# ScalarE's order around two global factors, the place of two low-rank products, and two V products ahead of the last transposes

### What is the reference?

```python
x = x + 0.5 * ffn(layernorm(x))        # stage f1
x = x + attn(layernorm(x))             # K, Q, V projections with rank-8 LoRA, 16 heads, softmax, output projection
x = x + 0.5 * ffn(layernorm(x))        # stage f2

def ffn(x):
    gf = global_net(x.mean(axis=1))    # 1024 -> 512 -> 256 -> 1, gelu, sigmoid: the global factor
    out = x
    for _ in range(3):
        tf = coupling_net(out)         # 1024 -> 1024 -> 512 -> 256 -> 1, gelu, sigmoid
        coupling = 0.1 + adaptive_range * (0.7 * gf + 0.3 * tf - 0.5) * 2.0
        out = out + coupling * twist(out)
    return out
```

### What does the change do?

The evictions of the net in hand (`l2`, `l3`, `l4`) come ahead of other ScalarE steps that were placed before them, in the start of both FFNs; `low 2` and `low 3` move forward into the V products before them; `TAIL` gives two more V products to the gap ahead of `th` (the transposes of the last net on TensorE), with their evictions (`LATE`) behind `he`; the last four `n2ap` (normalization of f1's result) move behind three and ten more steps of the middle stage. The number of products is unchanged; `FIRST`, from which the K=9 products are made in groups of four, goes from 35 to 37.

```diff
@@ mid_order
                 yield "mv", b, i
+                if half and b and i == 3:
+                    yield "low", 2
     for b in (2, 3):
-        yield "low", b
         for p in range(CH):
             yield "mk", b, p
...
             yield "mv", b, i
+            if b == 2 and i == 4:
+                yield "low", 3
@@ 
-TAIL = {8: (1, 1, 1, 1, 2, 2, 2, 2, 2), 9: (1, 1, 2, 2, 3, 11), 10: (1, 1, 1)}
+TAIL = {8: (1, 1, 1, 1, 2, 2, 2, 2, 2), 9: (1, 1, 2, 2, 3, 13), 10: (1, 1, 1)}
+LATE = 2
@@ scalar_turn
+        if t == NSL + 1:
+            gaps[8] = gaps[8][:-LATE]
...
                 yield from [("he", 0), ("he", 1)]
+                if f == "f1":
+                    yield from list(tail_fill(NSL + 1))[-1][-LATE:]
...
-            if f == "f1" and 0 <= t - 4 < NSL:
+            if f == "f1" and 0 <= t - 4 < NSL - 2:
                 yield from [("n2ap", 2 * t - 8), ("n2ap", 2 * t - 7)]
@@ scalar_order, f1
-        yield from net(0, 0, ([("ap", 9)], [("ap", 10)], [("g", 2, 0, 0)]))
-        yield from [("ap", 11), ("g", 2, 0, 1), ("v", 2, 0), ("ap", 12), ("ap", 13)]
-        yield from net(1, 0, ([("ap", 14)], [("v", 2, 1)], [("ap", 15)]))
+        yield from net(0, 0, ([], [("ap", 9), ("ap", 10)], [("g", 2, 0, 0)]))
+        yield from [("ap", 11), ("g", 2, 0, 1), ("v", 2, 0)]
+        yield from net(1, 0, ([], [("v", 2, 1), ("ap", 12)], [("ap", 13), ("ap", 14), ("ap", 15)]))
...
-        yield from [*net(2, 1), ("g", 4, 0, 0), ("g", 3, 1, 0), ("g", 3, 1, 1), ("g", 4, 0, 1)]
-        yield from [*net(1, 2), ("v", 4, 0), ("v", 4, 1), ("n2ap", 0), ("n2ap", 1)]
+        yield from [*net(2, 1), ("g", 4, 0, 0)]
+        yield from net(1, 2, ([], [("v", 4, 0)], []))
+        yield from [("g", 3, 1, 0), ("g", 3, 1, 1), ("v", 4, 1), ("g", 4, 0, 1), ("n2ap", 0), ("n2ap", 1)]
@@ scalar_order, f2
-        yield from [*net(0, 1), ("g", 1, 1, 0), ("g", 1, 1, 1), ("g", 2, 0, 1), ("v", 2, 0), ("v", 2, 1)]
+        yield from net(0, 1, ([], [("v", 2, 0)], []))
+        yield from [("v", 2, 1), ("g", 1, 1, 0), ("g", 1, 1, 1), ("g", 2, 0, 1)]
@@ scalar_order, end of f1
-        yield from list(mid_order())[len(HEAD):]
+        rest = list(mid_order())[len(HEAD):]
+        yield from [*rest[:3], ("n2ap", 12), ("n2ap", 13), *rest[3:10], ("n2ap", 14), ("n2ap", 15), *rest[10:]]
```

### Where does the old version spend its time?

The page is one execution under the profiler, slowest core; times in us unless marked ns, Lnnn a source line. Parts: engine busy times, 40 slices in busy tenths (PEclk is TensorE's granted clock), DMA queues, the critical chain, the costliest instruction groups (busy, mean ns, idle before and its releaser), DMA issues.

```text
span 1407.9 us, 23499 instructions; the slowest of 8 cores (1380.7 to 1407.9 us)
## 1 busy us (share of the span) xinstructions
PE 1249.6 (89%) x7938; PEld 579.2 (41%) x7938; DVE 754.6 (54%) x1453; ACT 900.3 (64%) x1169; POOL 114.4 (8%) x125
## 2 busy tenths in 40 slices
PE   4878799999978999888899999999999988899984
PEld 2445456654333334222223332333323344666652
DVE  3554877765332201355556556666666643566773
ACT  2545455554243222999999999999999343465544
POOL 3100000112010000000100001000000100011011
PEclk9979888888988999999999999999999999999997
DMA  9994367774570000400101131113111554266542
GB/s 192 214 152 81 75 121 121 150 132 98 86 164 16 1 0 1 150 1 1 45 24 53 38 68 39 39 38 68 38 39 38 105 140 71 51 149 147 121 120 106
DMA packets 178275, 115.88 MB, mean 82 GB/s; under 512 B 144096, under 2 KB 158176, under 8 KB 177648
## 3 DMA queue, kind: packets, MB, share of 16 engines
q1 hardware_dynamic: 152016, 58.23, 20.8%
q0 software_dynamic: 26144, 56.15, 17.6%
HBM read 68.79 MB, written 25.17 MB: 67 GB/s over the span
## 4 chain that ended last, share of the span: by engine, by line
PE 54%; ACT 23%; issue 9%; DVE 5%; DMA 5%; DVEq 2%; SPq 1%; ACTq 0%; POOL 0%; POOLq 0%
ACT PT L1362 19%; PE PS L577 11%; PE PS L617 10%; PE PS L1113 8%; PE PS L1310 4%; PE PS L1271 4%; PE PS L1329 4%; PE PS L1126 3%; PE PS L628 3%; DMA f2hT<-f2hb 2%; PE PS L1337 2%; PE PS L1138 1%; DVEq L795 1%; DVE st L794 1%; DMA f1hT<-f1hb 1%
## 5 line engine op out<-in xcount | busy, mean ns | idle before, releaser
L1362 ACT ACTIVATE PT<-PS,biasP 128x1024 bf16<-128x1024 f32 x512 | 520.1, 1159 | 16.0 <-PE PS L1310 15.9
L1310 PE MATMUL PS<-Q,K 64*128 64x512 bf16 x1024 | 200.7, 382 | 43.1 <-ACT PT L1362 39.8
L1329 PE MATMUL PS<-PT,vals 128*64 128x512 bf16 x1024 | 208.7, 404 | 0.6 <-ACT PT L1362 0.6
L1310 PEld LDWEIGHTS PS<-Q,K 64*128 64x128 bf16 x1024 | 57.4, 92 | 176.0 <-issue 175.8
L1373 DVE RECIPROCAL rec<-rec 64x512 f32<-64x512 f32 x32 | 107.1, 3345 | 3.3 <-issue 0.5
L617 PE MATMUL PS<-f1hT,wcn 128*128 128x256 bf16 x768 | 103.3, 302 | 4.0 <-DMA f1hT<-f1hb 2.1
L1329 PEld LDWEIGHTS PS<-PT,vals 128*64 128x64 bf16 x1024 | 56.1, 106 | 116.9 <-issue 116.9
L577 PE MATMUL PS<-f1wcn,XT 128*128 128x512 bf16 x384 | 103.2, 415 | 0.0
L1337 PE MATMUL PS<-PT,ones_c 128*32 128x512 bf16 x1024 | 102.4, 390 | 0.0
L577 PE MATMUL PS<-f2wcn,XT 128*128 128x512 bf16 x384 | 93.1, 384 | 4.3 <-ACT f2uv L736 4.3
L617 PE MATMUL PS<-f2hT,wcn 128*128 128x256 bf16 x768 | 90.9, 278 | 4.8 <-DMA f2hT<-f2hb 4.6
(11 more groups left out here) (223 smaller groups left out, 1556.7 us busy)
## 6 DMA issues: line engine op xcount, KB each, us to landing
f1xl<-xs POOLq DMA_DIRECT2D x22, 512.0 KB, 7.2
x1d<-f1xl POOLq DMA_DIRECT2D x16, 512.0 KB, 7.8
xr<-x1d SPq DMA_DIRECT2D x16, 512.0 KB, 3.5
x2d<-xr SPq DMA_DIRECT2D x16, 512.0 KB, 3.3
f2xl<-x2d POOLq DMA_DIRECT2D x16, 512.0 KB, 5.1
y<-f2xl POOLq DMA_DIRECT2D x16, 512.0 KB, 4.0
wpf<-Wpj SPq DMA_DIRECT2D x4, 1024.0 KB, 11.0
f1wcn<-cw POOLq DMA_DIRECT2D x2, 1024.0 KB, 17.1
```

Of the source, the lines that this page charges most:

```text
L1310: mm = pe.matmul(PS[0:128, s0 + 512 * h:s0 + 512 * h + QBL], KB[kt // 4][64 * h:64 * h + 64, ko:ko + 128], QB[qb][64 * h:64 * h + 64, p * ...
L1329: pe.matmul(PS[64 * h:64 * h + 64, o:o + QBL], vals[:, v:v + 64], PT[(g - 2) % 4][:, h * QBL:(h + 1) * QBL], start=(kt == 0), stop=(kt == ...
L1362: act.activation(PT[g % 4][:], PS[0:128, s0:s0 + 1024], AF.Exp, bias=biasP[:, p:p + 1], scale=0.125).then_inc(sem("t_exp"), 1)
```

### How fast was the old version?

| | |
|---|---|
| time, median of 3 | 1409.34 us |
| lowest | 1408.86 us |
| the profiled execution: time / span of its slowest core | 1409.44 / 1407.9 us |
| spans of the eight cores | 1380.7 to 1407.9 us |
| PE / ACT / DVE busy, share of the span | 89% / 64% / 54% |
| chain that ended last: PE / ACT / issue / DVE / DMA | 54 / 23 / 9 / 5 / 5% |

### What was predicted before the run?

TensorE was taken to bound the kernel, waiting only because ScalarE's order put a waiting step ahead of an eviction. Waits removed less waits added, 2 + 1.5 + 3 + 10 + 3 - 2 = 17.5 us, gave 1392 us, range 1381 to 1403.

### Faster or slower?

The edit saved 2.6% of the run time.

The changed kernel took 1372.75 us (median of 4, 1371.3 to 1373.72) against 1409.34: the ratio is 0.9741, 95% interval 0.9718 to 0.9765. Executions in which one die ended clearly behind the other (among them 1465 and 1513 us of before) are left out of every ratio, median and count here, unless a sentence says that it counts all. The ratio rests on two executions of before (1408.86 and 1409.34 us).

The account below looks back on a forecast made before the run.

Parts of the forecast that it names:

- the V products: End of f1: two V products fill the 4.25 us wait, the 6.71 us wait goes, squares take some back; together 10 us.
- the low-rank products: Middle stage, two waits of 6.2 us together: the second, about 3 us, vanishes; the first stays and grows by 2.
- VectorE's squares: End of f1: squares ready at about 427.7 us take back 1 or 2 us of the gain there.
- The remaining wait at the first low-rank product: Low 2 follows V product (1, 3)'s eviction, two normalizations and four copies: TensorE waits about 5.3 us, 2 more than before.
- the sum: Whole kernel: no work added, so waits that go less those that come: 2 + 1.5 + 3 + 10 + 3 - 2 = 17.5 us.
- The start of f1: Waits of 5.67 us before 89 us and 6.22 us before 172 us go; only 2 and 1.5 us are kept.
- an earlier global factor: Start of f1: the 5.67 us wait goes, but the chain through the last normalizations brings the factor only 2 us earlier.
- around slab 4: Start of f1: the 6.22 us wait goes, but the second tile's transpose needs some 4 us more; 1.5 us kept.
- this exchange: Start of f1, slab 4: gelu now behind the V eviction, its transpose some 4 us more before l2, against 6.22 us removed.
- The start of f2: Slab 3's uv products wait 4.25 us for V evictions behind three gelus; evictions go first, 3 us kept.
- The danger: Middle stage, 200 us: denser TensorE gets the lower rate seen from 180 to 345 us; some 35 us more, 1427 us.

### Why was the prediction right in its mechanism and too small in its size?

The forecast was 17.5 us less, 1392 us with a range from 1381 to 1403; measured were 1372.75 us against 1409.34. On two other chips, on which before had no core at the low clock described below, the same change took the kernel from 1398.4 to 1375.3 and from 1396.5 to 1374.7 us, a ratio of 0.984 on both. So 22 to 23 us of the measured gain are the change's own; the rest, some 14 us, came with a low clock on two cores that before had and the changed kernel had not, and whose cause is open.

**The main cause** is the end of f1 with the middle stage. From the copy of the last net's transposes to the first exponential a core took 170.0 us before and 153.5 after. With these edits alone, and both FFN starts as before, the stretch was 152.8 us and the kernel took 1381.22 us against 1398.42 beside it; the median core gained 17.3 us by them, of 22.0 by the whole change on that chip. The move of the low-rank products alone took the stretch to 158.2 us and the edits at the end of f1 alone to 162.4; together they give less than their sum, because with both a wait of 5.1 us at the first low-rank product is left, which the move alone takes away. ScalarE no longer stands at a normalization, for which VectorE isn't ready, ahead of evictions that TensorE needs.

**The waits there were forecast well.** The forecast gave 10 us for the V products and 1 us net for the low-rank products (3 off, 2 on). By the list of waits it was 4.25 to 0.3 us ahead of the last transposes, 6.71 to 0.9 us for the V eviction, 6.2 to 5.1 us for the low-rank copies and 0.7 to 1.9 us for VectorE's bound just ahead of attention: 9.7 us together against 11. (The gap ahead of the last transposes lies just before the stretch; the two V products that fill it stood inside the stretch before, so its time is gained there.) For VectorE's squares, which the forecast had ready at about 427.7 us, 1 or 2 us had been set aside; in the trace of before the first two started at 423.05 us and took 2.32 us together, and after the change TensorE waited for none. The remaining wait at the first low-rank product was forecast with 5.3 us and measured with 5.14.

**The first step that failed** is that the sum took a wait to cost its own length. The rest of the 16.5 us, 6.8 us, is put down to TensorE at half rate behind the waits. In before, 24 products behind the wait of 6.71 us took 8.12 us; 24 of the same shape took 5.35 where no wait preceded. The granted clock over the first 4 us behind that wait was 0.50, the 1.2 GHz level; over 5 us before it, with TensorE busy, it had been 1.00, the 2.4 GHz level (core 7 of before; in the first two lines us, busy time of PE, PEld, DVE, ACT and POOL, then PEclk, DMA share, GB/s):
```profile
414.00:419.00 5.00, 5.00 (x26) 1.89 (x24) 4.68 (x9) 0.00 (x0) 1.45 (x2) 1.00 0.97 257
426.00:430.00 4.00, 4.00 (x10) 1.44 (x11) 0.00 (x0) 1.28 (x3) 0.00 (x0) 0.50 0.57 105
...
449.51 5.35 PE L1113 MATMUL PS<-XT,Wk 128*128 128x512 bf16 x24
```
The two waits of 3.1 us show it best: with only the two low-rank products moved, both disappeared, 6.2 us, and the stretch became 11.8 us shorter, 158.2 us; on core 3 the same 714 recorded products kept TensorE busy for 149.75 us instead of 154.42. The row with the 8.12 us stood among the rows read, and was not used. The Trainium skill, "TensorE: Matmul & The Clock Gate", section "What's actually happening?", says that the half rate is the state that an idle TensorE falls back to, and activity releases it; the trace agrees, with 0.50 behind the wait. This step alone would not have carried the time out of the range: it is 6.8 us of it.

**The start of f1** was forecast with 3.5 us (2 from an earlier global factor, 1.5 around slab 4) and gave about 1.4, which is within the noise: alone its ratio was 0.9979 (0.9937 to 1.002), and the cores without the low clock went from 1386.8 to 1385.4 us. The factor did come 2.1 us earlier, from 96.8 to 94.7 us. But the waits moved instead of going: from 60 to 206 us those of TensorE on core 2 added up to 25.6 us before and 24.8 after. The wait of 6.22 us for an eviction became one of 5.70 us for a DMA transpose, because the gelu that feeds it was put behind a V eviction; the forecast had foreseen this exchange, only the 1.5 us that it kept were too many.

**The start of f2**, forecast with 3 us, gave 3.2 to 3.5: 237.2 us from f2's global sum to its last copy became 234.0 with that part alone and 233.7 with the whole change, and the wait of 4.25 us fell to 0.2. The stretch scatters by about as much between profiles, so the size is rough; both starts together gave the median core 4.7 us on the second chip.

**The second step that failed**, and the one that carried the time below the range: the sum started from the slowest core of before and put at nothing what that core could get back from its low clock. It ran behind its neighbours. Cores 6 and 7 had a granted clock of 0.81 over the window from 206 to 330 us, and ended at 1404.0 and 1407.9 us, the other six at a median of 1386.5. The forecast named this stretch only as a danger, 35 us more if it spread into the middle stage, and not as time that could be had back; in the changed kernel's profile no core showed it. It accounts for 14.4 of the 37.0 us between the slowest cores; without it the same gain would have ended near 1387 us, inside the range. Two cores of before over the same window (us, busy time of PE, PEld, DVE, ACT and POOL, then PEclk, DMA share, GB/s; core 7 first, then core 5):
```profile
206.00:330.00 124.00, 123.29 (x684) 69.00 (x682) 82.80 (x193) 64.58 (x115) 11.71 (x16) 0.81 0.66 119
...
206.00:330.00 124.00, 116.55 (x761) 69.52 (x759) 92.11 (x210) 72.03 (x128) 19.15 (x26) 0.99 0.69 138
```
Core 7 is busier and gets through fewer products (684 against 761). The danger was no invention: with the start of f1 alone six of eight cores had the low clock in the middle stage, at a price of 17 us (187 against 170), about half of the 35 that were forecast for it.

**Open** is whether the change takes these stretches away. For it: on the chip where 9 of 10 executions of before had cores with a mean clock under 0.955, with only the end of f1 changed none of 3 had, and with only the low-rank products moved 1 of 3. Counting all executions on that chip, it is 24 of 27 with the middle stage as before and 3 of 8 with either part of it changed, which is weaker. Against it: two other chips had none with before either, in 15 executions, so the chip matters, and in the experiments the whole change was not run on the first one. It is argued, not shown, that fewer waits make them rarer.

### What carries over to other kernels?

A wait of TensorE costs its length and then the half rate behind it: price it by the duration of the next products against the same products elsewhere, here 1.4 to 3 us per wait, so that two waits of 3.1 us were worth nearly 12. In a fixed program order a step that waits for a third engine must not stand ahead of an eviction; but look at what the moved step feeds, since its consumer may wait next, as the transpose of slab 4 did. Before forecasting a time that the slowest of eight cores sets, compare the cores: what separates that core from the median is a term of its own, and may come or go with the chip.

### What did the runs show of the hardware?

The third clock. Beside 0.50 and 1.00, core 7 of before shows 0.81 in every single microsecond looked at between 240 and 244 us, so down to one microsecond it is no switching between the two levels; eight products of 512 columns took 2.10 us from their start to the next start, instead of 1.73. On cores 6 and 7 it lasted from about 180 to 345 us and cost 17 to 21 us; with the start of f1 alone six cores had 0.80 to 0.81 from 460 to 540 us, at 17 us. With the start of f2 alone cores 4 and 5 had it before 206 us, so its place isn't fixed. A mean clock near 0.95, the mark of it, always came on whole pairs of neighbours (0 and 1, 2 and 3, 4 and 5, or 6 and 7): of the 18 executions of before and of the start of f1 alone on the first chip, eight had one such pair, seven two or three, one all four, two none.

The Trainium skill, "TensorE: Matmul & The Clock Gate", section "Seeing it yourself", describes a peak-current limiter that takes a whole die to 13/16 of the clock, 81.2%, under dense matmuls on several of its cores. The level agrees with the 0.81 here. The reach agrees in some executions only: with only the low-rank products moved, one execution of 1498.57 us had mean clocks of 0.811 to 0.825 on cores 0 to 3, a whole die, and 0.965 to 0.971 on the other four. But in the profiled execution of before cores 4 and 5, on the same die as 6 and 7 and with the same program, stayed at 0.98 over 210 to 320 us, and in 15 executions of before on two other chips no core had a mean clock under 0.955.
